# First self-attention: both score widths of a pair in one run, the next block's six projection parts dealt two, two, two, none

### What is the reference?

```python
q = jnp.einsum('bld,hdk->bhlk', source, Wq) + bq[None, :, None, :]     # 2 x 1024 tokens, 256 wide
k = jnp.einsum('bld,hdk->bhlk', source, Wk) + bk[None, :, None, :]     # 16 heads of 64
v = jnp.einsum('bld,hdk->bhlk', source, Wv) + bv[None, :, None, :]
scores = jnp.einsum('bhqd,bhkd->bhqk', q, k) / math.sqrt(dk)
mask = jnp.triu(jnp.full((Ln, Ln), -jnp.inf, dtype=scores.dtype), k=1)
attn = jax.nn.softmax(scores + mask, axis=2)
out = jnp.einsum('bhqk,bhkd->bhqd', attn, v)
heads = out.transpose(0, 2, 1, 3).reshape(out.shape[0], Ln, -1)
return heads @ Wc + bc
...
x = _layernorm(x + _L0_attn_ref(x, ...), axis=-1)
x = _layernorm(x + _L0_xattn_ref(x, ctx_768, ...), axis=-1)
```

### What was edited?

The narrow scores go into the projections' two banks (`ps_n`, one bank for each head) and follow the wide scores directly. The weighing of the pair before comes next, and then two whole projection parts: q in pair 0, k in pair 1, v in pair 2, none in pair 3. VectorE and ScalarE take the four score tiles of a pair in the order wide head 0, narrow 0, narrow 1, wide head 1; the scaling of the values moves ahead of the pair's maxima. In the last block eight parts of the folded weights are made instead of 16; fourteen follow the last weighing, dealt over five banks and alternately to VectorE and ScalarE. In the token stage GpSimd's first bias addition no longer waits for the last weighing, and some small tiles lie elsewhere in SBUF for that.

```diff
+    IN_BLOCK = 2 * (KT // 2)
+    BY_DVE = [kind != "vw" and n % 2 == 0 for n, (kind, _) in enumerate(ITEMS)]
...
-        self.first = (ps_p[:, 0:512], ps_p[:, 512:S])
-        self.second = (ps_o[:, 0:512], ps_o[:, 512:S]) + self.first
+    def use(self, ps_s, ps_o, ps_p, done, projected):
+        self.banks = ([ps_p[:, i * 512:(i + 1) * 512] for i in range(2)] + [ps_s[:, 0, 0:512], ps_s[:, 0, 512:S], ps_s[:, 1, 0:512]]
+                      + [ps_o[:, i * 512:(i + 1) * 512] for i in range(2)])
         self.done, self.projected = done, projected
 
+    def place(self, n):
+        if n < self.IN_BLOCK:
+            return n % 2
+        if n < self.N_VW:
+            return (n - self.IN_BLOCK) % 5
+        return (5, 6, 0, 1)[(n - self.N_VW) % 4]
+
     def bank(self, n):
-        return self.first[n % 2] if n < self.N_VW else self.second[(n - self.N_VW) % 4]
+        return self.banks[self.place(n)]
+
+    def bank_free(self, pe, n):
+        before = [i for i in range(n) if self.place(i) == self.place(n)]
+        if before:
+            self.taken(pe, before[-1])
+        elif self.place(n) >= 5:
+            pe.wait_ge(self.done[0], self.done[1])
+        elif self.place(n) >= 2:
+            pe.wait_ge(self.scored[0], self.scored[1])
...
-            if 2 <= n < self.N_VW:
-                self.taken(pe, n - 2)
-            if self.N_VW <= n < self.N_VW + 2:
-                pe.wait_ge(self.done[0], self.done[1])
-            if n >= self.N_VW + 2:
-                self.taken(pe, n - 4)
+            self.bank_free(pe, n)
...
+        ps_n = ps_p.rearrange("p (h n) -> p h n", h=2)
+        AT_PAIR = ((0, 1), (2, 3), (4, 5), ())
+        PAIR_OF = (0, 0, 1, 1, 2, 2)
+        MAX_AT = ((1, 4), (2, 3))
+
...
-                if u % 2 == 0 and i < 2 and m > 0:
-                    pe.wait_ge(v_out, (m - 1) * 2 + half + 1)
-                if u % 2 == 0 and i >= 2:
-                    pe.wait_ge(qk_out, m * 4 + i - 1)
+                if u % 2 == 0 and m == 0 and i >= 2:
+                    pe.wait_ge(qk_out, i - 1)
+                if u % 2 == 0 and m > 0:
+                    pe.wait_ge(maxed, ((m - 1) * PAIRS + PAIR_OF[i]) * 4 + 2 + half)
...
-            def score(n):
-                m, j = n // KT, n % KT
-                if j == 0:
+            def score_wide(i):
+                m, p = i // PAIRS, i % PAIRS
+                if p == 0:
                     pe.wait_ge(qk_out, (m + 1) * 4)
-                if n > 0:
-                    pe.wait_ge(maxed, n * 2)
-                q0 = ORDER[j] * P
+                if i > 0:
+                    pe.wait_ge(maxed, i * 4)
+                q0 = ORDER[2 * p] * P
                 for lo, hi in pieces(q0):
                     for h in range(2):
                         rows = slice(h * DH, (h + 1) * DH)
                         mm = pe.matmul(ps_s[:, h, lo:hi], k_t[rows, m % 2, q0:q0 + P], q_t[rows, m % 2, lo:hi], start=True, stop=True)
                         if hi == S:
                             mm.then_inc(scores, 1)
+
+            def score_narrow(i):
+                m, p = i // PAIRS, i % PAIRS
+                if p == 0:
+                    pe.wait_ge(v_out, m * 2 + 2)
+                if p == 3 and m + 1 < NB:
+                    pe.wait_ge(v_out, (m + 1) * 2 + 2)
+                if 0 < p < 3 and m + 1 < NB:
+                    pe.wait_ge(qk_out, (m + 1) * 4 + 2 * p)
+                if p > 0 and m + 1 == NB:
+                    start.taken(pe, 2 * p - 2)
+                    start.taken(pe, 2 * p - 1)
+                q0 = ORDER[2 * p + 1] * P
+                for h in range(2):
+                    rows = slice(h * DH, (h + 1) * DH)
+                    pe.matmul(ps_n[:, h, q0 - HALF:HALF], k_t[rows, m % 2, q0:q0 + P], q_t[rows, m % 2, q0:S],
+                              start=True, stop=True).then_inc(scores, 1)
...
             for i in range(NB * PAIRS + 1):
                 m, p = i // PAIRS, i % PAIRS
-                late = m == NB - 1
                 if i == NB * PAIRS:
                     start.out_projection(pe, 0)
-                    start.tensor(pe, 16, 19)
                 if i < NB * PAIRS:
-                    score(2 * i)
-                    if late:
-                        start.tensor(pe, 4 * p, 4 * p + 2)
+                    score_wide(i)
                     if i == 0:
                         ready.queries(pe, spare[0])
-                    if m + 1 < NB:
-                        for u in range(p * UNITS // PAIRS, (p + 1) * UNITS // PAIRS):
-                            project(m + 1, u)
-                    score(2 * i + 1)
-                    if late:
-                        start.tensor(pe, 4 * p + 2, 4 * p + 4)
+                    score_narrow(i)
                 if i > 0:
                     weigh(2 * i - 2)
                     weigh(2 * i - 1)
-            start.tensor(pe, 19, start.N_VW)
+                if m + 1 < NB:
+                    for part in AT_PAIR[p]:
+                        project(m + 1, 2 * part)
+                        project(m + 1, 2 * part + 1)
+                if m == NB - 1:
+                    for h in range(2):
+                        pe.wait_ge(maxed, i * 4 + 2 + h)
+                        start.tensor(pe, 2 * p + h, 2 * p + h + 1)
+            start.tensor(pe, 2 * PAIRS, start.N_VW)
...
-                act.wait_ge(maxed, n * 2 + h + 1)
+                act.wait_ge(maxed, n // 2 * 4 + MAX_AT[n % 2][h])
...
-                late = m == NB - 1
                 exponential(2 * i, 0)
-                exponential(2 * i, 1)
-                if late:
-                    start.scalar(act, 4 * p, 4 * p + 2)
-                if m + 1 < NB:
-                    for part in ((0,), (1, 2), (3,), ())[p]:
-                        take_qk(m + 1, part)
                 exponential(2 * i + 1, 0)
                 exponential(2 * i + 1, 1)
-                if late:
-                    start.scalar(act, 4 * p + 2, 4 * p + 4)
-            start.scalar(act, 16, 19)
+                exponential(2 * i, 1)
+                if m + 1 < NB:
+                    for part in AT_PAIR[p]:
+                        if part < 4:
+                            take_qk(m + 1, part)
+                else:
+                    start.scalar(act, 2 * p, 2 * p + 2)
+            start.scalar(act, 2 * PAIRS, 2 * PAIRS + 6)
             take_out(NB - 1)
-            start.scalar(act, 19, start.N_VW)
+            start.scalar(act, 2 * PAIRS + 6, start.N_VW)
...
-                nc.vector.tensor_tensor_reduce(probs[:, j % PB, h, q0:S], ps_s[:, h, q0:S], hide[:, 0:S - q0], -1.0, 3.4e38,
+                held = ps_n[:, h, q0 - HALF:HALF] if j % 2 else ps_s[:, h, q0:S]
+                nc.vector.tensor_tensor_reduce(probs[:, j % PB, h, q0:S], held, hide[:, 0:S - q0], -1.0, 3.4e38,
                                                ALU.add, ALU.min, negmax[:, m % 2, j, h:h + 1]).then_inc(maxed, 1)
...
             for i in range(NB * PAIRS):
                 m, p = i // PAIRS, i % PAIRS
+                if i > 0:
+                    scale_v(i - 1)
                 masked(2 * i, 0)
-                masked(2 * i, 1)
                 if i == 0:
                     ready.take_queries(nc, dve, spare[0], keep)
-                if i > 0:
-                    scale_v(i - 1)
-                if m == NB - 1:
-                    start.vector(dve, 4 * p, 4 * p + 2)
                 masked(2 * i + 1, 0)
                 masked(2 * i + 1, 1)
+                masked(2 * i, 1)
                 if m == NB - 1:
-                    start.vector(dve, 4 * p + 2, 4 * p + 4)
-                if p == PAIRS - 1 and m + 1 < NB:
+                    start.vector(dve, 2 * p, 2 * p + 2)
+                elif p == 2:
                     take_v(m + 1, 0)
                     take_v(m + 1, 1)
...
-                    start.vector(dve, 16, start.N_VW)
+                    start.vector(dve, start.IN_BLOCK, start.IN_BLOCK + 4)
                     at(x1_of, 0)
+                    start.vector(dve, start.IN_BLOCK + 4, start.IN_BLOCK + 6)
                     at(queries_of, 0)
+                    start.vector(dve, start.IN_BLOCK + 6, start.N_VW)
...
+                if u == 0:
+                    pool.wait_ge(start.scored[0], start.scored[1])
+                    pool.wait_ge(start.v_clear, 3)
+                    nc.gpsimd.memset(nrm[:, :, D - 1:D], 1.0).then_inc(ones, 1)
                 at(add_bc, 0)
+                if u == 1:
+                    pool.wait_ge(start.weighed[0], start.weighed[1])
+                    nc.gpsimd.memset(x3[:, :, 3:4], 1.0).then_inc(ones, 1)
+                    nc.gpsimd.memset(nxt.hide[:, 0:S - P], 0.0).then_inc(nxt.zeros, 1)
```

More of the change, by code:

```diff
@@ L151 @@
     N_VW = N - B * len(BLK)
-    BY_DVE = [kind == "k" or kind == "w" and n % 2 == 0 for n, (kind, _) in enumerate(ITEMS)]
+    IN_BLOCK = 2 * (KT // 2)
+    BY_DVE = [kind != "vw" and n % 2 == 0 for n, (kind, _) in enumerate(ITEMS)]
     def __init__(self, nc, t, keep, given, base):
```

(58 more changed lines are left out.)

6 lines of the change are left out of this document (removed).

### Where does the old version spend its time?

One profiled execution on the slowest core, in us unless ns is written; L12 is line 12 of the kernel. 1 busy time (PEld: TensorE's weight loads), 2 busy tenths in 40 slices (PEclk: granted clock), 3 DMA queues, 4 the chain that ended last, 5 costly groups with the idle time before them and its releaser, 6 DMA issues.

```text
span 1023.4 us, 14153 instructions
## 1 busy us (share of the span) xinstructions
PE 984.0 (96%) x4820; PEld 606.7 (59%) x4820; DVE 606.7 (59%) x1747; ACT 532.3 (52%) x1336; POOL 213.2 (21%) x376
## 2 busy tenths in 40 slices
PE   7999999999999999999899999999998799989997
PEld 4544444444444444444677777777775476867885
DVE  2547454566555454545345888888887534456776
ACT  1555555555555555554354667575764333335552
POOL 0400000000000000002132343444433201135664
PEclk9999999999999999999999999999999989999999
DMA  9210100101012100002211012102001040101100
GB/s 328 104 37 21 37 21 9 33 21 37 21 37 83 37 21 1 21 21 73 70 57 53 1 53 72 53 2 73 1 12 52 0 149 26 47 26 37 42 32 31
DMA packets 25307, 47.40 MB, mean 46 GB/s; under 512 B 2301, under 2 KB 15764, under 8 KB 24340
## 3 DMA queue, kind: packets, MB, share of 16 engines
q1 hardware_dynamic: 25236, 46.50, 13.5%
HBM read 31.80 MB, written 14.68 MB: 45 GB/s over the span
## 4 chain that ended last, share of the span: by engine, by line
PE 88%; issue 5%; DVE 4%; POOL 2%; ACT 1%; DMA 1%; POOLq 0%; SPq 0%; DVEq 0%
PE a_ps_s L627 14%; PE a_ps_o L643 12%; PE a_ps_p L605 11%; PE t_ps_c L1341 6%; PE a_ps_p L612 6%; PE t_ps_w L1321 6%; PE t_ps_a L209 4%; PE t_ps_o L1925 3%; PE t_ps_s L1907 3%; PE a_ps_o L921 3%; PE a_ps_s L900 3%; PE t_ps_w L1329 2%; PE t_ps_f L1942 2%; PE t_ps_x L1396 2%; PE t_ps_c L1378 1%
## 5 line engine op out<-in xcount | busy, mean ns | idle before, releaser
L713 ACT ACTIVATE a_probs<-a_probs,a_negmax 128x1024 f32<-128x1024 f32 (+7 forms) x256 | 196.2, 768 | 211.7 <-DVE a_negmax L762 211.7
L762 DVE CUSTOM_DVE_ANT_0 a_probs<-a_ps_s,a_hide 128x1024 f32<-128x1024 f32 (+7 forms) x256 | 183.8, 756 | 202.7 <-PE a_ps_s L627 202.7
L627 PE MATMUL a_ps_s<-a_q_t,a_k_t 64*128 64x512 f32 (+3 forms) x768 | 158.9, 517 | 2.7 <-DVE a_negmax L762 2.7
L643 PE MATMUL a_ps_o<-a_probs,a_v_s 128*64 128x512 f32 (+3 forms) x768 | 138.0, 494 | 0.2 <-DVE a_v_s L774 0.2
L605 PE MATMUL a_ps_p<-a_xt,a_w 128*128 128x512 f32 x256 | 124.5, 621 | 7.6 <-DMA a_xt<-in_xt 7.6
L627 PEld LDWEIGHTS a_ps_s<-a_q_t,a_k_t 64*128 64x128 f32 x768 | 61.2, 185 | 73.2 <-issue 38.0
L643 PEld LDWEIGHTS a_ps_o<-a_probs,a_v_s 128*64 128x64 f32 x768 | 48.3, 136 | 82.4 <-issue 78.1
L605 PEld LDWEIGHTS a_ps_p<-a_xt,a_w 128*128 128x128 f32 x256 | 45.7, 193 | 81.9 <-issue 73.5
L612 PEld LDWEIGHTS a_ps_p<-a_w,a_xt 128*128 128x128 f32 x512 | 60.8, 192 | 19.4 <-issue 19.4
L1321 PE MATMUL t_ps_w<-k_wk,t_nt 128*128 128x390 f32 (+1 forms) x192 | 70.6, 517 | 1.4 <-ACT t_nt L1466 1.3
L1478 ACT ACTIVATE t_pr<-t_ps_w,t_mx 128x78 f32<-128x78 f32 x256 | 60.4, 335 | 17.4 <-DVE t_mx L1592 17.2
(11 more groups left out here) (211 smaller groups left out, 1506.9 us busy)
## 6 DMA issues: line engine op xcount, KB each, us to landing
d_heads<-a_out SPq DMA_DIRECT2D x16, 512.0 KB, 2.8
t_heads<-d_heads SPq DMA_DIRECT2D x8, 1024.0 KB, 5.5
a_w<-in_a_w SPq DMA_DIRECT2D x8, 384.0 KB, 3.9
x_wkv<-in_w_t SPq DMA_DIRECT2D x2, 1024.0 KB, 11.9
t_xb<-in_x SPq DMA_DIRECT2D x8, 256.0 KB, 5.7
d_x<-t_x SPq DMA_DIRECT2D x4, 512.0 KB, 6.9
a_xb<-d_x SPq DMA_DIRECT2D x2, 1024.0 KB, 8.4
d_x<-a_x SPq DMA_DIRECT2D x16, 128.0 KB, 1.7
```

Source lines behind the costliest of these rows:

```text
L627: mm = pe.matmul(ps_s[:, h, lo:hi], k_t[rows, m % 2, q0:q0 + P], q_t[rows, m % 2, lo:hi], start=True, stop=True)
L643: mm = pe.matmul(ps_o[rows, lo:hi], v_s[:, j % PB, rows], probs[:, j % PB, h, lo:hi], start=j == 0, stop=last)
L713: nc.scalar.activation(probs[:, j % PB, h, kt * P:S], probs[:, j % PB, h, kt * P:S], ACT.Exp, bias=negmax[:, m % 2, j, h:h + 1], scale=-1. ...
L762: nc.vector.tensor_tensor_reduce(probs[:, j % PB, h, q0:S], ps_s[:, h, q0:S], hide[:, 0:S - q0], -1.0, 3.4e38, ALU.add, ALU.min, negmax[:, ...
```

### How long did it take before?

| what | before |
|---|---|
| median of the runs | 1022.42 us |
| profiled execution, and its span | 1025.23 us, 1023.4 us |
| PE busy over the span | 984.0 us (96%) |
| DVE, ACT busy | 606.7 us, 532.3 us |
| PE, DVE, ACT busy from 285.40 to 314.30 us, one block of the first self-attention | 28.90, 14.79, 16.09 us |
| share of the chain that ended last: PE | 88% |
| of it, scores L627, weighing L643, projections L605 and L612 | 14%, 12%, 11% and 6% |
| granted TensorE clock over the execution | 0.991 |

### Faster or slower?

The edit saved 1.4% of the run time.

The changed kernel takes 1009.98 us (median of 4 runs, 1008.56 to 1011.28) beside 1022.95 us for the kernel before: a ratio of 0.9864, with a 95% interval of 0.985 to 0.9877. The profiled execution has a span of 1009.4 us against 1023.4, so 14.0 us less. One execution in what follows, of the kernel with sixteen parts, two banks and GpSimd held, ran at a granted clock of 0.65 throughout (1440.62 us); it is left out of the times and ratios.

A forecast was written before the change was run, and what follows sets the result against it. TensorE was taken to bound the first self-attention. Saving 10.5 us in blocks and 2.5 to 3 us at the hand-over, less 1.5 us for quantisation, gave 12 us less: 1010.5 us, range 1004.5 to 1018.

The forecast's parts named there:

- The main step: First self-attention blocks: eleven instead of sixteen changes of tile shape, 0.7 us saved in each of fifteen blocks, 10.5 us.
- two other terms: Hand-over to the token stage, 2.5 to 3 us saved; first block, given no term apart from 0.7 us a block.
- five drains of 0.21 us fewer: TensorE's changes of tile shape in a self-attention block: eleven instead of sixteen, 1.05 us a block as an upper bound.
- 0.3 us of new waiting: Self-attention block, fourth pair without projections: sums' reciprocals and scaling come about as late as the next weighing, 0.3 us wait.
- The wait at the block's end: Fourth pair, only 1.9 us of weighing before the next pair's scores: part of 0.3 us of wait a block.
- Going from wide to narrow scores: Within each pair's scores: wide and narrow in one run, with no drain counted between them.
- The weight quantisation: VectorE's quantising of weights: may take back 1.5 us of the saving.
- The hand-over: To the token stage: fourteen parts behind the last block cover 2.5 us of waiting for folded weights' copies, saving 2.5 to 3 us.
- The step that failed: Hand-over estimate: the 2.5 us wait for folded weights' copies was taken as what could be saved, 2.5 to 3 us.
- The first block: First self-attention block: given no term of its own; 0.7 us was to be saved in each of fifteen blocks.
- The strongest way to the other side: Every pair waits for VectorE and ScalarE through the one-deep wide score bank, 1.5 us a block, about 1029 us; slower: 0.07.

### Why was the prediction right in the sum, and wrong in two terms?

The kernel was forecast at 1010.5 us and took 1009.98. The main step was right, in mechanism and size; two other terms were off by about 6 us each in opposite directions and cancelled, so that the sum came this close by luck. In the traces the span fell by 14.0 us: 9.3 in fourteen steady blocks, 9.3 from the last block to the token stage's first cross scores, 0.6 elsewhere, no more than the start varies by from trace to trace, and 5.15 lost in the first block.

**The main cause: fewer changes of tile shape.** The forecast had five drains of 0.21 us fewer in each block, less 0.3 us of new waiting, so 0.7 us for each of fifteen blocks. An ordinary block fell from 28.92 to 28.14 us, 0.78 us. That the pause belongs to the change, and not to a signal between engines, was shown by adding changes and nothing else: with each pair's weighing and projections interleaved, six more changes a block, a block took 29.31 to 29.37 us, 0.20 us for each, and the kernel 1027.18 us, which is more than the kernel before. The wait at the block's end, guessed as part of the 0.3 us, is 0.21 us. Going from wide to narrow scores, guessed as free, costs 0.08 to 0.12 us, and from narrow scores to weighing costs 0.10 to 0.14 us and not 0.21; these two errors cancel. The weight quantisation was to take back 1.5 us and takes 2.0, in two blocks. All in all fourteen blocks gave 9.3 us, where the terms gave 9.0 for fifteen.

**The hand-over was mis-sized.** The forecast had 2.5 to 3 us, for one wait of TensorE for a copied folded weight. From the last block's start to the first cross scores the time fell by 9.3 us, from 53.86 to 44.57. The step that failed took the largest wait in a list for the whole of what could be had there, and left the last block itself out. Two things make up the 9.3 us. About 5.9 us stay when sixteen parts stand in the last block, the rest is dealt over two banks and GpSimd is held until the last weighing is done (47.92 us): they belong to what that run left in place, the new order of the pair and of the parts, and the alternate dealing of the copies. By the starts in the two traces 3.7 of the 5.9 us lie in the last block and 2.3 behind it, where the six remaining parts are made. The rows of the kernel before name what was there. In the last block it is 2.9 us of waits (0.48, 0.95, 0.34, 0.68 and 0.42) and eight more changes of shape, an estimated 1.6 us at 0.20 each, together more than the 3.7. Behind it, it is 2.2 us of wait and a granted clock of 0.79: the copy that TensorE waited for stood on VectorE behind the token stage's first residual, and TensorE had a single part of 1.3 us to make before it, where it had three in the run put back. That the order did it is read from the traces; no run took the order and the dealing of the copies apart. The other 3.35 us are a pair that works only together: more parts left behind the last weighing (fourteen instead of six), and five banks for them instead of two. From the last block's start, fourteen in two banks took 47.91 us, six in five banks 47.60, six in two 47.92 (GpSimd held there), fourteen in five 44.57. With fourteen parts in two banks TensorE waited for copies; with six in five banks it used them up and waited 1.35 us for the next stage's tile. GpSimd's earlier start, part of the change, gave nothing: with it put back alone the stretch took 44.63 us.

**The first block was missed.** It was taken as a block like the others, 0.7 us shorter, and lost 5.15 us. The dependence was in the code: projections now wait for the narrow scores' maxima, and VectorE casts a matrix to bf16 ahead of them. The cast took 4.18 us, because GpSimd was in the midst of a 4.5 us operation, and TensorE waited 4.76 us with no older work to do. With the cast moved to a later pair alone it took 0.22 us, the first block 29.51 us instead of 34.33, and the kernel 1006.0 us. With the cast in place the loss varies by execution: the same first block took 30.72 to 34.56 us in six traces, with waits of TensorE of 2.6 to 4.8 us and a granted clock of 1.00 to 0.57 over the stretch, so a wait here could cost more than its length. The 2.16 us of the same cast stood in the trace before, under cover of projections. The forecast looked at the steady blocks and never followed the first pair through its new order.

**The strongest way to the other side**, as forecast, was 1.5 us of wait for VectorE and ScalarE in each block. It did not come: only 0.21 us a block did, and about 1 us in two of them.

**What the dealing two, two, two, none is worth.** Dealt two, two, one, one, a block took 28.12 us against 28.14: the empty fourth pair saves one drain and pays it back in waiting. The gain lies in whole parts behind one weighing and in wide and narrow scores in one run.

### What carries over to other kernels?

Where TensorE is busy throughout, count the changes of tile shape in its order: here each cost 0.2 us, and putting work of one shape together was worth 0.78 us of 28.92. A new order takes cover away, so follow the first and the last pass through it as well as the steady one, and look for small operations of VectorE on SBUF data that now stand on the path beside a long operation of GpSimd: here a cast took up to 4.18 us instead of 0.22, and a scaling of the values 3.62 instead of 0.43. Leaving independent work behind for a hand-over paid here only with the banks to run ahead in: more parts or more banks alone gave 0.0 to 0.3 us, both together 3.35.

### What did the runs show of the hardware?

A cast of 128x128 f32 to bf16 on VectorE took 0.22 us alone, and 2.03 to 4.18 us in nine traces in which GpSimd had begun an operation on SBUF data of 4.5 us before it; each time the two ended within 0.1 us of each other. With the cast moved away, a multiplication of two 128x256 f32 operands in SBUF took 3.62 us instead of 0.43 beside GpSimd's next operation of 3.60 us, and ended 0.3 us after it. After TensorE's wait of 4.76 us the granted clock over 30 to 38 us was 0.79, a mean of its two levels, and the two projection parts behind the wait took 5.06 us instead of 3.63; with a wait of 0.66 us at the same place it stayed at 1.00. A change of shape cost TensorE 0.10 to 0.21 us by the pair of shapes, 0.20 us in the mean of those that were added, and a change of operands and banks within a shape 0.08 to 0.12 us, where wide scores are followed by narrow ones.
